# A transformer block: the feed-forward's third tile placed ahead of the cross attention's reciprocals and the self attention's projection

**Profiler page.** One profiled execution on the slowest core, in us unless ns is written; L12 is line 12 of the kernel. 1 busy time (PEld: TensorE's weight loads), 2 busy tenths in 40 slices (PEclk: granted clock), 3 DMA queues, 4 the chain that ended last, 5 costly groups with the idle time before them and its releaser, 6 DMA issues.

```text
span 760.8 us, 17094 instructions; the slowest of 8 cores (754.6 to 760.8 us)
## 1 busy us (share of the span) xinstructions
PE 596.7 (78%) x5754; PEld 420.6 (55%) x5754; DVE 487.2 (64%) x1017; ACT 309.2 (41%) x449; POOL 185.2 (24%) x189
## 2 busy tenths in 40 slices
PE   0675844585557999799979988898899888986887
PEld 0552422342334678467746774677467636874776
DVE  4739766548665678667867795788578645551521
ACT  0305602463215623652374346434643563335222
POOL 4009004401330033113311330133023202320322
PEclk9975865688667999899999999999999988999899
DMA  8740130104000301040104010401040111000100
GB/s 240 251 139 20 34 71 17 31 3 103 20 26 7 89 18 48 21 92 16 49 20 99 24 32 20 99 24 32 31 93 19 34 23 32 27 19 3 23 18 17
DMA packets 35891, 37.69 MB, mean 50 GB/s; under 512 B 10728, under 2 KB 31760, under 8 KB 35296
## 3 DMA queue, kind: packets, MB, share of 16 engines
q1 hardware_dynamic: 33408, 26.94, 14.4%
q10 hardware_dynamic: 2400, 9.67, 4.0%
HBM read 14.21 MB, written 2.62 MB: 22 GB/s over the span
## 4 chain that ended last, share of the span: by engine, by line
PE 59%; DVE 18%; issue 9%; ACT 6%; DMA 3%; SPq 2%; POOL 1%; DVEq 1%; ACTq 0%; POOLq 0%
PE ps L981 34%; PE ps L1207 7%; PE ps L1110 5%; DVE m_q L1677 5%; ACT probs L788 2%; PE ps L1073 2%; PE ps L974 2%; PE ps L1032 2%; PE ps L920 2%; PE ps L1054 2%; SPq L395 2%; PE ps L1084 1%; PE ps L1122 1%; DMA q<-m_row 1%; DMA x_in<-in_x 1%
## 5 line engine op out<-in xcount | busy, mean ns | idle before, releaser
L981 PE MATMUL ps<-ah,w 128*128 128x256 f16 x960 | 156.6, 277 | 4.2 <-DVE ah L1602 2.3
L601 POOL TENSOR_TENSOR ff_l<-ff_g,ff_h 128x256 fp32r<-128x256 f32 x80 | 60.6, 757 | 322.7 <-ACT ff_h L824 322.4
L981 PEld LDWEIGHTS ps<-ah,w 128*128 128x128 f16 x960 | 95.2, 99 | 26.3 <-issue 13.2
L788 ACT ACTIVATE probs<-ps,sc 128x1024 f32<-128x1024 f32 x80 | 85.6, 1110 | 45.5 <-PE ps L1073 45.1
L1677 DVE TENSOR_REDUCE m_q<-ps 128x4 f32<-128x1024 f32 x80 | 94.2, 1214 | 7.4 <-PE ps L1032 7.3
L981 PE MATMUL ps<-al,w 128*128 128x256 f16 x320 | 88.6, 277 | 0.0
L814 ACT ACTIVATE ff_g<-ps,cvec,sc 128x256 f32<-128x256 f32 x80 | 45.0, 563 | 98.8 <-PE ps L981 96.7
L1728 DVE SCALAR_TENSOR_TENSOR ff_g<-ps,cvec,ff_g 128x256 f32<-128x256 f32 x80 | 38.5, 481 | 54.9 <-ACT ff_g L814 52.4
L824 ACT ACTIVATE ff_h<-ff_g 128x256 fp32r<-128x256 f32 x80 | 33.3, 416 | 98.6 <-DVE ff_g L1728 90.7
L1032 PE MATMUL ps<-k,q 63*128 63x256 f16 x320 | 34.5, 310 | 43.3 <-DVE m_q L1677 25.3
L1207 PE MATMUL ps<-w_h,ff_h 128*128 128x320 f32 x160 | 56.3, 352 | 10.2 <-POOL ff_l L601 10.2
(11 more groups left out here) (179 smaller groups left out, 1256.8 us busy)
## 6 DMA issues: line engine op xcount, KB each, us to landing
w<-in_w ACTq DMA_DIRECT2D x3, 1152.0 KB, 23.1
o_c<-o_raw SPq DMA_DIRECT2D x16, 192.0 KB, 3.7
x_in<-in_x SPq DMA_DIRECT2D x8, 320.0 KB, 2.9
out<-late SPq DMA_DIRECT2D x8, 320.0 KB, 2.2
q<-qk_h SPq DMA_DIRECT2D x16, 128.0 KB, 2.1
o_c<-o_raw SPq DMA_DIRECT2D x16, 128.0 KB, 3.7
q<-q_h SPq DMA_DIRECT2D x16, 128.0 KB, 2.1
k<-qk_h SPq DMA_DIRECT2D x14, 128.0 KB, 2.4
```

What stands on the lines that cost most here:

```text
L601: nc.gpsimd.tensor_tensor(ff_l[:, m % 2], ff_g[:, m % 2], ff_h[:, m % 2].bitcast(f32), ALU.subtract).then_inc(ffl_done.sem, 1)
L788: nc.scalar.activation(probs[:, T % NP, :], flat[s][:, :], ACT.Exp, scale=sc[:, E1:E1 + 1]).then_inc(exp_done[0].sem, 1)
L981: last = mm(dst, lhs, rhs, start=(n == 0), stop=(n == len(pairs) - 1))
```

**Timings so far.**

- time, median of 3 runs: 762.85 us (762.15 to 763.04)
- profiled execution's own time: 762.3 us
- its span (slowest core): 760.8 us
- spans of the 8 cores: 754.6 to 760.8 us
- PE (TensorE matmul) busy: 596.7 us, 78%
- DVE (VectorE) busy: 487.2 us, 64%
- ACT (ScalarE) busy: 309.2 us, 41%
- POOL (GpSimd) busy: 185.2 us, 24%
- POOL low part of a tile, L601, 80 times: 757 ns each
- chain that ended last: PE 59%, DVE 18%, issue 9%, ACT 6%

**Computes.**

```python
h1 = ln(x, n1_g, n1_b)
x = attn(h1, h1, q1, k1, v1, o1_w, o1_b) + x
h2 = ln(x, n2_g, n2_b)
x = attn(h2, context, q2, k2, v2, o2_w, o2_b) + x      # context: 77 tokens
h3 = ln(x, n3_g, n3_b)
proj = h3 @ ff_w1 + ff_b1                              # 320 -> 2560
a, g = split(proj, 2)
return a * gelu(g) @ ff_w2 + ff_b2 + x                 # 1280 -> 320
```

**Patch.** On TensorE the first product of tile 2 goes ahead of the cross attention's spread and the self attention's projection; the second product of tile 0, which came with it, stays behind that projection. On ScalarE the gelu and cast of tile 2 go ahead of the cross output's cast, on VectorE the tile's multiplication goes ahead of the cross output's, of the self attention's residual and of the second norm's statistics, and on GpSimd the tile's low part goes ahead of the cross output's.

```diff
@@ POOL, step
                 tile(1)
+                tile(2)
                 if CROSS in on:
                     out_lo(1, i - 1)
                 if SELF in on:
                     rstd(1, i)
-                tile(2)
@@ ACT, step
                 if FFN in on:
-                    gelu(1, i - 2)
-                    ff_hi(1, i - 2)
+                    for m in (1, 2):
+                        gelu(m, i - 2)
+                        ff_hi(m, i - 2)
                 if CROSS in on:
                     out_hi_part(1, i - 1)
-                if (i, 1) in W1_CUT_AT:
-                    cut_w1(W1_CUT_AT[i, 1])
-                for m in range(2, NM):
+                for m in (1, 2):
+                    if (i, m) in W1_CUT_AT:
+                        cut_w1(W1_CUT_AT[i, m])
+                for m in range(3, NM):
@@ PE, step
                 if QKV in on and SELF in on and not early(on):
                     values(i + 1, take(tab, ("v", 0), i))
+                if FFN in on:
+                    ff1(2, i - 2, bank_of)
                 if CROSS in on:
                     spread_rec(1, i - 1, take(tab, ("rb", 1), i))
                 if SELF in on:
                     out_proj(0, i, take(tab, ("oproj", 0), i))
-                tile(2)
+                if FFN in on:
+                    ff2(0, i - 2, on)
                 if CROSS in on:
                     out_proj(1, i - 1, take(tab, ("oproj", 1), i))
```

**After the run.** The kernel now needs 2.6% more time.

The changed kernel takes 781.93 us (median of 8 runs, 780.4 to 784.16) against 762.44 us for the kernel before (median of 8). The ratio is 1.0263, 95% interval 1.0246 to 1.028: slower by 19.5 us.

The account below looks back on a forecast made before the run. The prediction took the full steps to be bound by TensorE and its instruction order. Six steps at 3.3 us made 20 us at most, less 3 us, added to the kernel before: 780 us, range 773 to 785.

Parts of the forecast that it names:

- The chain from the cast to the projection: Start of the cross output's cast to the cross projection: 3.43 us, starting only after tile 0's second product; projection 3.3 us later.
- What the move gains: TensorE, before the spread of the cross attention's reciprocals: the moved first product hides the whole 0.66 us wait, nothing more.
- The 3 us taken off: Deducted from the six steps' 20 us at most, for later TensorE waits and a longer hidden wait in the last full step.
- The hidden wait: TensorE's wait before the spread, 0.66 us in the step shown; probably longer in the last full step, without next item's values.
- Later waits of TensorE: TensorE's later waits, some tenths of a microsecond to 1.3 us each, may take back a little of the loss.
- fits beside the cast: GpSimd's low part of tile 2, 757 ns, was said to fit beside the cast.
- The other side: TensorE does not wait for the cross chain, only the 0.66 us counts: about 759 us; faster by over 0.2% had chance 0.03.

**Why the prediction came out as it did.**

The forecast was 780 us in 773 to 785, slower; measured were 781.93 us against 762.44 us. The main cause is the one forecast: on ScalarE and GpSimd the third tile's cast and low part stand ahead of those of the cross attention's output, and that cast waits for a buffer that TensorE frees only after the self attention's projection. TensorE then waits 3.56 us before the cross projection in each of the six full steps (those in which all parts of the pipeline run), 21.4 us in all. With that cast and low part alone put back behind the output's, the kernel took 763.34 us; with the buffer freed early by an earlier second product and the new order kept, 763.95 us.

The mechanism held. That the total came so close is partly luck, as the terms show.

- **The chain from the cast to the projection.** It was forecast that the cross projection starts about 3.9 us after TensorE is ready. Measured: 3.56 us. The chain was read as 3.43 us between two starts, but TensorE had arrived later than it had to; in a step of the changed kernel, from the cast's start at 343.06 to the projection at 346.20, it is 3.14 us. The size was 0.3 us too large, 2 us in six steps.
- **What the move gains.** The forecast took the wait of 0.66 us before the spread of the reciprocals, read in one step, for every step. Over six steps those waits are 7.7 us before and 1.3 us after: 6.4 us, not 4.0 us. So the net cost of a step is (21.4 - 6.4) / 6 = 2.5 us, not 3.3 us.
- **The 3 us taken off.** Two reasons were given. The hidden wait would be longer in the last full step: this held, it was 3.1 us before and 1.3 us after, 1.1 us more gain than 0.66 us. Later waits of TensorE would shrink: this step failed, all its other waits in the six steps grew, from 36.6 to 37.9 us. By luck the 3 us also stood for 1.3 us of gain missed in the steps between. With them the forecast had 16.8 us of net waits; the two waits that the change moves make 15.0 us, all waits 16.3 us.
- **TensorE's clock.** The forecast had no term for it. The six steps grew by 19.6 us, 3.3 us more than all waits. In the changed kernel the granted clock fell at the end of the new wait or right behind it in 29 of the first 32 full steps (four on each of 8 cores), and a step with such a fall took 77.45 us in place of 75.84 us. In the kernel before it fell in none of these 32 near that place. But as falls elsewhere changed too, the low clock lasted only 4.6 us longer in the six steps, at half the full clock, so at most 2.3 us go to it; about 1 us stays open.
- **Outside the six steps.** The forecast had nothing there. The steps ahead of them became 2.6 us shorter. It is GpSimd's order that does it: with only the tile's cast put back on ScalarE the six steps began at 257.1 us, and with GpSimd put back too at 259.8 us (260.2 us before). The missing clock and this missing gain work against each other.
- **GpSimd.** It was said that the tile's low part "fits beside the cast" and costs nothing. That is true in the changed kernel, but the order is a lock of its own: with the tile's cast alone put back on ScalarE the kernel still took 778.61 us, and TensorE still waited 3.51 us, because GpSimd stood at the tile's low part.
- **The other side, about 759 us if TensorE did not wait for the cross chain.** It did not come even with only TensorE's order changed, 761.07 us: the first product had also covered the cross chain, which then kept TensorE waiting 1.33 us before the projection.

The Trainium skill, page "PSUM — Partial Sum Buffer", section "Engine vs sequencer instructions", states that the queues of ScalarE, VectorE and GpSimd are strict FIFO. The trace agrees: in that step the output's multiplication was done at 341.40, but its cast on ScalarE stayed behind the waiting one until 343.06.

**What to carry to other kernels.**

When an instruction is moved ahead on several engines at once, ask of each engine what the moved one waits for, and whether that is now released behind something that must come later: a double buffer is such a release. A filler moved ahead of a wait also leaves the place where it covered another; here the move on TensorE alone gained 6.4 us and lost 7.9 us in six steps. When testing such a case, put every lock back at once: the cast alone put back on ScalarE gave 3.3 us, the cast and GpSimd's low part together gave 18.6 us.

**What the runs showed of the hardware that was not expected.**

A wait of TensorE can cost more than its length. Counted over the first four full steps of the 8 cores, the granted clock fell at the end of the 3.56 us waits of the changed kernel or right behind them in 29 of 32 steps, and a step with one fall took 1.6 us more (77.45 against 75.84 us). With only the tile's cast put back and waits of 3.5 us it was 25 of 32. Behind waits of 2.2 to 2.6 us (second product of tile 0 moved up too) it fell in 1 of 32, behind 1.7 to 2.7 us (cast and low part put back) in 2 of 32, and behind 1.3 us (the move on TensorE alone) in none. The Trainium skill, page "TensorE: Matmul & The Clock Gate", Part 1, states that the throttled clock is the default state and activity releases it; the falls behind the waits agree.

The length of the wait does not decide it alone. In the last two of the six full steps the clock fell at the 3.56 us waits in only 6 of 16 cases (10 of 16 with only the tile's cast put back). In the sixth step it fell at a wait of 2.7 us on all 8 cores (second product of tile 0 moved up too), and in the kernel before at the 3.07 us wait before the spread on 6 of 8.

The falls in the attention stage changed as well. They stand in 22 of the first 32 full steps in the kernel before, in 17 with cast and low part put back and in 14 with the second product moved up, and these two kernels had 14.9 and 17.8 us at the low clock in the six steps against 27.4 us. With the move on TensorE alone they stand in 30 of 32, with 25.6 us. Why is open. The clock makes up for most of the 5 to 7 us that the two kernels wait longer than the kernel before, and they come out within 2 us of it.
